# Another split of a graph network's sums: 57 dense blocks and 84 gathered groups in 14 turns, for 55 and 88 in 11

**Profiler page.** The page is one execution under the profiler, slowest core; times in us unless marked ns, Lnnn a source line. Parts: engine busy times, 40 slices in busy tenths (PEclk is TensorE's granted clock), DMA queues, the critical chain, the costliest instruction groups (busy, mean ns, idle before and its releaser), DMA issues.

```text
span 8941.3 us, 152440 instructions
## 1 busy us (share of the span) xinstructions
PE 6853.9 (77%) x51509; PEld 5466.2 (61%) x51509; DVE 3307.7 (37%) x6450; ACT 752.3 (8%) x1453; POOL 6451.8 (72%) x6672
## 2 busy tenths in 40 slices
PE   0455555544899989998999899989998777777777
PEld 0344444333677767776777677767777566666666
DVE  6433334332334333333222222223333444444443
ACT  2000000000011100000000000000000111111111
POOL 0777777777577767776777677767775777777776
PEclk9777777777999999999999999999999999999999
DMA  8763333332666666666666666666665555555554
GB/s 209 253 204 102 102 102 102 101 102 82 180 181 181 181 190 180 182 181 190 171 172 171 186 170 171 170 189 175 179 182 154 142 140 143 144 144 139 143 142 125
DMA packets 884250, 1420.62 MB, mean 159 GB/s; under 512 B 319719, under 2 KB 705097, under 8 KB 884009
## 3 DMA queue, kind: packets, MB, share of 16 engines
q1 hardware_dynamic: 538776, 849.57, 31.3%
q0 software_dynamic: 212992, 371.73, 18.6%
q10 hardware_dynamic: 132242, 196.70, 6.2%
HBM read 1229.65 MB, written 187.69 MB: 159 GB/s over the span
## 4 chain that ended last, share of the span: by engine, by line
POOL 62%; issue 21%; PE 9%; DMA 3%; DVE 2%; SPq 1%; ACT 1%; ACTq 0%; DVEq 0%; POOLq 0%
POOL GF L703 23%; POOL GF L714 15%; POOL work L714 15%; POOL amat L724 8%; PE PS L2124 6%; DMA xres<-work 1%; PE PS L2106 1%; DMA amat<-SVAL,ADDR 1%; PE PS L1986 0%; DMA newparts<-KEYC 0%; DMA work<-keys 0%; PE PS L1967 0%; DMA table<-work 0%; SPq L431 0%; DMA GF<-newparts,SRC 0%
## 5 line engine op out<-in xcount | busy, mean ns | idle before, releaser
L2124 PE MATMUL PS<-PARTS,work 128*128 128x288 bf16 (+1 forms) x32340 | 4304.1, 293 | 667.5 <-DMA work<-amat 633.6
L2124 PEld LDWEIGHTS PS<-PARTS,work 128*128 128x128 fp8e4 x32340 | 3236.3, 100 | 1544.9 <-issue 682.6
L703 POOL DMA_INDIRECT GF<-table,SRC x2272 | 2190.1, 964 | 752.3 <-issue 690.1
L714 POOL DMA_INDIRECT GF<-newparts,SRC x1760 | 1692.8, 962 | 703.1 <-issue 534.6
L714 POOL DMA_INDIRECT work<-newparts,SRC x1760 | 1705.8, 969 | 536.5 <-issue 535.9
L724 POOL DMA_INDIRECT amat<-SVAL,ADDR x864 | 848.5, 982 | 385.0 <-issue 258.4
L1596 DVE TENSOR_TENSOR work<-PS,REL 128x1024 bf16<-128x1024 f32 (+1 forms) x724 | 879.1, 1215 | 0.3 <-issue 0.3
L1687 DVE TENSOR_REDUCE ADDR<-PS 128x96 f32<-128x288 f32 x440 | 201.4, 458 | 1508.6 <-PE PS L2106 1499.9
L1601 DVE TENSOR_TENSOR AGG<-AGG,PS 96x128 f32 (+1 forms) x724 | 205.6, 284 | 1357.0 <-PE PS L2033 584.1
L1811 DVE TENSOR_TENSOR work<-work,PS 128x1024 f32<-128x1024 int32 x196 | 393.0, 2005 | 766.6 <-PE PS L2049 761.3
L2047 PE MATMUL PS<-work,QW 128*96 128x512 f32 x784 | 428.5, 629 | 262.2 <-DMA GF<-table,SRC 259.8
(11 more groups left out here) (252 smaller groups left out, 4034.7 us busy)
## 6 DMA issues: line engine op xcount, KB each, us to landing
work<-amat SPq DMA_DIRECT2D x2310, 224.0 KB
work<-in_dst_dram SPq DMA_DIRECT2D x196, 512.0 KB, 5.3
amat<-QW ACTq DMA_DIRECT2D x55, 1568.0 KB, 6.6
work<-in_edge_attr_dram SPq DMA_DIRECT2D x196, 384.0 KB
work<-keys SPq DMA_DIRECT2D x108, 640.0 KB, 6.4
GF<-table,SRC POOLq DMA_INDIRECT x2272
PARTS<-newparts SPq DMA_DIRECT2D x35, 1008.0 KB, 9.8
GF<-newparts,SRC POOLq DMA_INDIRECT x1760
```

Of the source, the lines that this page charges most:

```text
L703: pool.indirect_dma_start(G[:, k, i, 0:D], None, table_rows[a % 2], bass.IndirectOffsetOnAxis(ap=SRC[:, tile:tile + 1], axis=0)).then_inc( ...
L714: pool.indirect_dma_start(GP[g % PLACE][:, i, :], None, part_rows[a % 2], bass.IndirectOffsetOnAxis(ap=SRC[:, tile:tile + 1], axis=0)).the ...
L2124: last = pe.matmul(PS[:, DENSE_B[b], 0:width], AB[m][:, jj * WIN:(jj + 1) * WIN].bitcast(FP8), PARTS[:, j * stride:j * stride + width], st ...
```

**Timings so far.**

- median time: 8922.17 us
- profiled execution, its own time: 8943.1 us
- its span: 8941.3 us
- PE busy, share of the span: 6853.9 us, 77%
- POOL busy, share of the span: 6451.8 us, 72%
- DVE busy, share of the span: 3307.7 us, 37%
- POOL's share of the chain that ended last: 62%
- mean granted TensorE clock: 0.919

**Computes.**

```python
h = relu(layernorm(x)); x = x + L0(h)   # two sums over the edges
h = relu(layernorm(x)); x = x + L1(h)   # one
h = relu(layernorm(x)); x = x + L2(h)   # three
h = relu(layernorm(x)); x = x + L3(h)   # the edge network
# a sum over the edges, in each of them:
agg = jax.ops.segment_sum(h_nb[edge_src], edge_dst, num_segments=n)
# one of the steps that follow on the nodes (L2):
h = x @ W
msg = h[src] * norm[:, None]
out = jax.ops.segment_sum(msg, dst, num_segments=num_nodes) + b
```

**Modification.** The dense part covers 57 blocks (112 groups) and the gathered part 84 groups. An aggregation has 14 turns of four blocks and six groups in six slots; a fifth block lies in the first turn (the first aggregation, which trails by one block, has three there and six in its last turn). The node sets are of four and three tiles in three steps each, so that what lay in the fourth step moves to the third. In the first aggregation the last three groups' gathers are issued behind all scatters, and the last block is no longer computed behind the turns but in the last of them, with the test whether the fast path may be taken. PE's waits for the buffers of a node set are put a little later, the dense sums alternate between two PSUM banks (before, a third served the fifth block), and piece 4 of the new parts is loaded with the late ones.

```diff
-DB = 55
-DG = 108
+DB = 57
+DG = 112
...
-TURNS, SLOTS, SIDE = 11, 8, 5
+TURNS, SLOTS, SIDE = 14, 6, 4
...
-COUNTS = (2, 1, 1, 1, 2, 1, 1, 1)
+COUNTS = (2, 1, 1, 2, 1, 1)
...
-UNIT_AT = 4
+UNIT_AT = 3
...
-SLOT_OF = ((0, UNIT_AT), (2, 5))
+SLOT_OF = ((0, UNIT_AT), (2, UNIT_AT))
...
-        DENSE_B, DENSE_T = (2, 3, 2, 3, 5), (0, 1, 0, 1, 2)
+        DENSE_B = (2, 3)
...
             if half == 0:
-                return u * 5, 5, u * 2
-            return u * 4 + DB, 3 if isinstance(u, int) and u == TURNS - 1 else 4, u * 2 + 1
+                return u * 4, 5 if isinstance(u, int) and u == TURNS - 1 else 4, u * 2
+            return u * 3 + DB, 2 if isinstance(u, int) and u == TURNS - 1 else 3, u * 2 + 1
+
+        def turn_blocks(first, start, last):
+
+            if first:
+                return SIDE + 2 * last, -1
+            return (SIDE + 1, 0) if start else (SIDE, 1)
+
+        def pieces_of(first, start, last, s):
+
+
+            n, off = turn_blocks(first, start, last)
+            return [(off + q // AC, q % AC) for q in range(n * AC * s // SLOTS, n * AC * (s + 1) // SLOTS)
+                    if not start or off + q // AC >= 0]
...
-                    load_parts(a, (0, 1, 2, 4, 5))
+                    load_parts(a, (0, 1, 2, 5))
...
-                    load_parts(a, (3, 6))
+                    load_parts(a, (3, 4, 6))
...
-                    for m in range(upto, (s + 1) * GG // DG):
+                    for m in range(upto, (s + 1) * (GG - HELD) // DG):
                         rows_of(0, m // TPG, m % TPG)
-                    upto = (s + 1) * GG // DG
+                    upto = (s + 1) * (GG - HELD) // DG
+                for m in range(upto, GG * TPG):
+                    rows_of(0, m // TPG, m % TPG)
...
-                if name != "l2c" and q == (3 if name == "l0b" else 2):
+                if name != "l2c" and q == 2:
                     second_part(s, phase, half, u)
-                if name in ("l1", "l2a", "l2b") and q == 2 or name == "l2c" and q == 1:
-                    evict(phase, half, u)
-                if name != "l2c" and q == (2 if name == "l0a" else 3):
+                    if name in ("l1", "l2a", "l2b"):
+                        evict(phase, half, u)
                     store_parts(s, phase, half, u)
...
                 pe.wait_ge(s["hts"], before(s, "hts", phase, half, u))
-                pe.wait_ge(s["read"], before(s, "read", phase, half, u))
+                if n > 4:
+                    pe.wait_ge(s["read"], before(s, "read", phase, half, u))
...
-                turn(0, start=True)
-                with pe.Fori(1, TURNS) as i:
-                    turn(i)
-                if first:
-                    pe.wait_ge(s_dv, COUNTED)
-                    pe.transpose(PS[0:1, 7, 0:P], col[:, 5:6], ident[:, :]).then_inc(s_pe, 1)
-                    for m in range(AC):
-                        if m == TURN_AT:
-                            turn_sums(DB - 2, SIDE - 1)
-                        piece(DB - 1, 0, m)
-                turn_sums(DB - 1, 0 if first else SIDE - 1)
+                turn(0, 0, 0, start=True)
+                with pe.Fori(0, TURNS // 2 - 1) as k:
+                    turn(k * 2 + 1, k, 1)
+                    turn(k * 2 + 2, k + 1, 0)
+                turn(TURNS - 1, TURNS // 2 - 1, 1, last=True)
+                turn_sums(DB - 1, (DB - 1) % 2)
```

More of the change, by code:

```diff
@@ L78 @@
 ORDER = (1, 3, 5, 7, 0, 2, 4, 6)
-SHARE = [range(SIDE * AC * k // SLOTS, SIDE * AC * (k + 1) // SLOTS) for k in range(SLOTS)]
+HELD = 3
 PLACE = 4
 LEAD = 5
-COUNTS = (2, 1, 1, 1, 2, 1, 1, 1)
+COUNTS = (2, 1, 1, 2, 1, 1)
 PW, PQ = 3 * D + 2, 3 * D
@@ L89 @@
 HALVES, UNITS = 2, 2 * TURNS
-UNIT_AT = 4
-LATE = 3
+UNIT_AT = 3
+LATE, EIGHT = 3, 8
 FOURS = NT // 4
@@ L169, in build @@
         AB = [work[:, 2048 + k * ACW // 4:2048 + (k + 1) * ACW // 4].bitcast(U8) for k in range(AC)]
-        DSB = [work[:, 11400 + k * (D + 1):11400 + (k + 1) * (D + 1)] for k in range(3)]
+        DSB = [work[:, 11400 + k * (D + 1):11400 + (k + 1) * (D + 1)] for k in range(2)]
         KB = [work[:, 8840 + k * KW:8840 + (k + 1) * KW] for k in range(2)]
@@ L924, in load_x @@
                 if cut:
-                    act.dma_start(xl[0:N % P, 2 * D:3 * D], src[N - N % P:N, :]).then_inc(n_xt, 16)
+                    act.dma_start(xl[0:N % P, (n - 1) * D:n * D], src[N - N % P:N, :]).then_inc(n_xt, 16)
             def next_x(phase, half, u):
@@ L952, in step @@
                     root(s, phase, half, u, 1)
+                if name == "l2c" and q == 1:
+                    evict(phase, half, u)
                 if name != "l2c" and q == (2 if name == "l0b" else 1):
@@ L955, in step @@
                     first_part(s, phase, half, u)
-                if name != "l2c" and q == (3 if name == "l0b" else 2):
+                if name != "l2c" and q == 2:
                     second_part(s, phase, half, u)
-                if name in ("l1", "l2a", "l2b") and q == 2 or name == "l2c" and q == 1:
-                    evict(phase, half, u)
-                if name != "l2c" and q == (2 if name == "l0a" else 3):
+                    if name in ("l1", "l2a", "l2b"):
+                        evict(phase, half, u)
                     store_parts(s, phase, half, u)
-                if name == "l2c" and q == 3:
+                if name == "l2c" and q == 2:
                     store_rows(s, phase, half, u)
-                if q == 3:
+                if q == 2:
                     next_x(phase, half, u)
@@ L999, in unit @@
             def unit(s, phase, half, u):
-                for q in range(4):
+                for q in range(3):
                     step(s, phase, q, half, u)
@@ L1010, in node_in @@
                     first_part(S, 0, v % 2, v // 2)
-                    if v % 2:
+                    if v % 2 and v // 2 < ZERO_1 - ZERO_0:
                         clear_block(ZERO_0 + v // 2)
@@ L1015, in nodes @@
             def nodes(s, phase):
-                with act.Fori(0, TURNS - 1) as u:
+                with act.Fori(0, TURNS - 2) as u:
                     for half in range(HALVES):
                         unit(s, phase, half, u)
+                for half in range(HALVES):
+                    unit(s, phase, half, TURNS - 2)
                 last_x(phase)
@@ L1039, in turn @@
                                 e += 1
-                        for half in range(HALVES):
+                        for half in (1, 0) if s == SLOT_OF[first][1] else (0, 1):
                             q = s - SLOT_OF[first][half]
-                            if start or not 0 <= q < 4:
+                            if start or not 0 <= q < 3:
                                 continue
@@ L1333, in _ @@
             link(dve.tensor_tensor(ok, ok, clear_of, ALU.mult))
-            ends_n, g1 = FOURS - 1, SLOTS + LATE
+            ends_n, g1 = FOURS - 1, EIGHT + LATE
             link(stt(out=NE_ROW[:, 0:ends_n], in0=IOF[0:1, 0:ends_n], scalar=-float(4 * WIN),
-                     in1=BASE_F[:, g1:g1 + (ends_n - 1) * SLOTS + 1:SLOTS], op0=ALU.mult, op1=ALU.add))
+                     in1=BASE_F[:, g1:g1 + (ends_n - 1) * EIGHT + 1:EIGHT], op0=ALU.mult, op1=ALU.add))
             link(dve.tensor_reduce(on_time, NE_ROW[:, 0:ends_n], AX, ALU.min))
@@ L1453, in finish @@
                     residual(phase, half, u)
-                    if size == 3:
+                    if apart(phase, half, u):
                         dve.wait_ge(n_xt, 32)
@@ L1528, in step @@
                     return
[L1529 to L1533, removed]
+                if q == 2 and name == "l2c":
+                    halves(half, u)
+                elif q == 2:
                     rest(s, phase, half, u)
-                if q == (2 if name == "l0a" else 3):
                     third_part(s, phase, half, u)
             def unit(s, phase, half, u):
-                for q in range(4):
+                for q in range(3):
                     for after in (False, True):
@@ L1575, in node_in @@
                     dve.wait_ge(n_in[v % 4], 16 * (v // 4 + 1))
-                    if size == 3:
+                    if v == UNITS - 1:
                         dve.wait_ge(n_xt, 16)
@@ L1651, in beside @@
                 rows = D + 1 if first else D
-                g0, b0, off = a * GG, a * DB, -1 if first else 0
+                g0, b0 = a * GG, a * DB
                 one_hots = OH if first else OHB
@@ L1662, in values, with sum_parts @@
                                           ALU.is_equal, ALU.add, accum_out=MULT[:, bass.ds(tile, 1)]).then_inc(s_cnt, 1)
-                def sum_parts(d, b):
-                    bank, tile = DENSE_B[b], DSB[DENSE_T[b]]
+                def sum_parts(d, k):
+                    bank, tile = DENSE_B[k], DSB[k]
                     dve.wait_ge(d_mm, d * AC + (b0 + 2) * AC)
@@ L1672, in sum_parts, with add_block @@
                     last.then_inc(d_cp, 1)
-                def add_block(d, b, windows):
```

(67 more changed lines are left out.)

4 lines of the change are left out of this document (2 added, 2 removed).

**After the run.** About level: a run takes 0.29% less time than it did.

The changed kernel takes 8899.94 us (median of 12 runs, 8894.65 to 8905.12) where the kernel before takes 8924.65 us in the same comparison (12 runs): the ratio is 0.9971, 95% interval 0.9962 to 0.9980. It is faster by 0.3%, some 25 us, where 150 us were forecast; 8899.94 lies above the range of 8715 to 8850.

A forecast was written before the change was run, and what follows sets the result against it. POOL's gathers were taken to bound aggregations three to five, and PE the second and sixth. Gains of 3 x 38 + 2 x 20 = 154 us, say 150, gave 8772 us, range 8715 to 8850.

The forecast's parts named there:

- the pacing by POOL's gathers in aggregations three, four and five: Aggregations three to five: POOL's gathers set the pace, so 32 fewer gathers gain about 38 us in each.
- PE takes over and the gain is about 20 us each: Second and sixth aggregations: PE, at 900 to 905 us, becomes the slower engine, leaving gains of about 20 us each.
- some 22 us of other waits: Second and sixth aggregations: PE's waits, put at some 22 us, added to its busy time and its new work.
- 21 us of added work: PE in each aggregation: 196 dense matmuls more, 25 us, less 32 one-hot matmuls, 5 us: 21 us more.
- the earlier last block: First aggregation: hiding the last block may save 10 us, which six more node sets in the set-up give back.
- The way to the other side: Shorter turns leave PE waiting for node steps, 1 us in each of 84 slots; kernel about 9010 us; slower 0.08.
- the slack of a slot: Each slot of an aggregation: half a microsecond of slack, set against shorter turns that leave PE waiting for node steps.

**Why the prediction was wrong.**

The direction was right, and so was the pacing by POOL's gathers in aggregations three, four and five: 32 gathers fewer were to give 38 us each and gave 43. What failed is the step on the second and sixth aggregations, "PE takes over and the gain is about 20 us each", and in it the term of "some 22 us of other waits", for which no row was shown. For the second the forecast added 860 us of PE's busy time, 21 us of added work and these 22; the changed kernel's PE was busy for 918.4 us there and waited 126.5 us. That the kernel came out faster at all is luck in part: the third to sixth aggregations together gained 38 us more than forecast, 22 of them in the sixth and against the forecast's own argument.

- **The main cause is the second aggregation's node step, which lost its fourth step.** It has two normalisations behind each other. With three steps the second one, the making and storing of the parts (three bf16 parts of each row, which the next aggregation reads) and the reload of x (the node features) all fall into the last step, which on DVE and ACT begins when PE is already in the next set's slot. This is a chain of 10.6 us, and PE's own work in the slot ends 3.6 us before it. PE waited 70 us there, and ran 168 us at 1.2 GHz where it had been 79. The aggregation went from 929.6 to 1047.3 us; the forecast had it 20 us shorter. With nothing but the second normalisation, and the stores of rows that hang on it, moved one step ahead it took 920.6 us and the whole kernel 8780.8 us, 119 us less than as changed; PE's waits for ACT there fell from 70.2 to 2.4 us and its busy time, for the same matmuls, from 918.4 to 866.9. The sum counted PE's busy time against POOL's and set 22 us for all other waits; it did not follow the node step's own chain through a slot.
- **Part of that chain was one wait on ACT.** The reload of x waits until the store from the same buffer has landed, and both had come into one step. With only the load moved into the next set's first step the second aggregation took 989.0 us and the kernel 8846.7 us, so this part, with the clock that hangs on it, is worth some 58 of the 127 us that moving the normalisation gave.
- **A second cost was not seen at all: PE's loop.** Since six slots don't divide by four buffers, the loop body became two turns long, and at each jump back PE stood still for about 6 us, 29 us in the second aggregation. With the turns of that aggregation written out behind each other, beside the moved normalisation, the stops were gone, the aggregation took 880.6 us and the kernel 8751.1 us. In the third to fifth aggregations the changed kernel shows PE waits on issue too (27.4 us in the fourth, ahead of the dense matmuls, 13 of them in four stops of about 3 us at even distances of 121 us), but POOL is the slower one there: it waited for PE for 1.2 us or less in each, so hardly anything was lost.
- **PE was not too slow for 57 blocks.** The forecast gave the second aggregation 900 to 905 us with PE as the slower engine. With both hindrances taken away it ran at POOL's pace, 49 us below the kernel before, and POOL waited 0.3 us for PE. The sixth likewise gained 42.5 us instead of 20. The busy time of a stretch, 860 and 857 us, had been taken for work at a fixed price that has to lie inside POOL's gathers. Part of it lies in the waits at the borders: before the change PE was busy for 41 of the 60 us in which POOL waited at the end of the sixth. Part of it is the clock: 79 us of the second lay at 1.2 GHz before the change and 24 us with both hindrances gone, where PE was busy for 853.6 us, less than before, although it did two blocks more. How much either part gives back was not tested by itself. In the sixth, besides, PE's waits for ACT's copies fell from 46.6 to 7.3 us, a cause that was not tested either.
- **The first aggregation lost 20.8 us where nothing was forecast.** The trace splits this: POOL's first scatter starts 13.0 us later (215.2 to 228.2 us), behind the set-up with 28 node sets instead of 22; its 1,568 operations take 2.7 us more; and the wait at the end grew from 58.4 to 63.5 us, where the earlier last block was to save 10. None of the three was tested by a run.
- **The way to the other side was named, but spread over the wrong place.** It had shorter turns leave PE waiting for the node steps, 1 us in each of 84 slots and in every aggregation. It came in one aggregation, at 3.3 us in 21 of its sets. Its figures were off as well: the slack of a slot, half a microsecond in the text, is by the forecast's own sum 887 - 866 = 21 us over 84 slots, a quarter, and 1 us more of PE in each of them gives 866 + 84 = 950 us, not some 940.

The loss of clock was part of the second aggregation's loss, some 50 us of it: with PE's idle time filled by added matmuls the time at 1.2 GHz fell from 168 to 68 us, and the aggregation got 16 us shorter although fill and rest of wait were 33.5 us longer than the wait they stood for. The Trainium skill, page "TensorE: Matmul & The Clock Gate", section "HAM oscillation — how this bites in real kernels", describes a like pattern, waits between short runs of matmuls that let each run start at half rate. The trace agrees on the start at half rate, with 14 matmuls in 3.57 us behind such a wait and 1.88 us elsewhere, though the runs between the waits are some 30 us long here.

**What to carry to other kernels.**

When stages share one frame of slots, check the stage with the longest serial chain beside the paced engine: in this kernel merging a step away cost nothing in the four aggregations where PE hardly waited for the chain, and in the one where it did, PE paid an overhang of 3.3 us 21 times in 28 sets, with the clock's fall on top. Busy time over a stretch tells which engine is loaded, but not whether a chain over two other engines is longer than a slot; add up that chain from the timeline first. A longer loop body is a cost of its own, to be looked for as idle time on "issue" at even distances.

**What the runs showed of the hardware that had not been expected.**

A jump back over a loop body of two turns stopped PE for 5.6 to 6.2 us; the loop of one turn, before the change, had no such stops in the second aggregation, and its instruction queue moved 79 packets in the whole run against 424. The same turns without the jump ran without stops, though code was loaded all the while (59 packets in the aggregation, 74 with the loop). The Trainium skill, page "Runtime: NRT & Kernel Launch", section "Instruction fetch mechanics", says that loading runs ahead in sequence and that a taken branch to code that is no longer held has to fetch it before going on; the runs agree, with 5 stops and 29 us in an aggregation with the jumps and none without. The section has two blocks of code held at a time; here more were, since before the change ten packets of 16,384 bytes came from 2294 to 2460 us, over the turn ahead of the loop and the loop's first pass, and none over its other nine passes up to 3200 us, which did not stop.

That PE's clock is worth some 50 us of a stage through waits of only 2.7 to 3.8 us, some 35 us apart, was not in the forecast either: behind each of the 20 longest of them PE ran at 1.2 GHz for a while, and the same matmuls took 51.5 us less of busy time once the waits were gone.
